# Row maxima by two heads instead of four, clearing transfers issued by ScalarE ahead of attention, and routing places four head places sooner in the last steps

**Profiler page.** One profiled execution on the slowest core, in us unless ns is written; L12 is line 12 of the kernel. 1 busy time (PEld: TensorE's weight loads), 2 busy tenths in 40 slices (PEclk: granted clock), 3 DMA queues, 4 the chain that ended last, 5 costly groups with the idle time before them and its releaser, 6 DMA issues.

```text
span 811.1 us, 15518 instructions
## 1 busy us (share of the span) xinstructions
PE 555.9 (69%) x3937; PEld 447.5 (55%) x3937; DVE 624.2 (77%) x1687; ACT 435.8 (54%) x735; POOL 347.8 (43%) x392
## 2 busy tenths in 40 slices
PE   2040000147788797978876537999999999999983
PEld 1030000035555464645543327899999999999972
DVE  6789999806757999988777565677877778778588
ACT  3587776034656655557444110667666767677310
POOL 7870000022112245647516565356666666666400
PEclk9999999977999988989878558999999999999996
DMA  8999997087668064563742123656686676556496
GB/s 319 406 418 426 425 427 318 11 129 131 149 103 137 2 120 86 118 88 95 128 127 85 69 97 107 173 175 202 202 248 206 183 225 179 167 177 180 136 419 246
DMA packets 71885, 154.96 MB, mean 191 GB/s; under 512 B 10590, under 2 KB 53909, under 8 KB 67974
## 3 DMA queue, kind: packets, MB, share of 16 engines
q1 hardware_dynamic: 55846, 114.67, 48.9%
q0 software_dynamic: 13056, 36.55, 12.4%
q10 hardware_dynamic: 2942, 3.25, 1.1%
HBM read 153.63 MB, written 45.56 MB: 246 GB/s over the span
## 4 chain that ended last, share of the span: by engine, by line
PE 43%; DVE 27%; DMA 13%; issue 6%; ACT 4%; POOL 3%; SPq 2%; DVEq 0%; ACTq 0%; POOLq 0%
PE pT L1688 17%; DMA ring<-in_table 8%; PE pF L1696 8%; DVE ring L960 7%; PE pS L1678 4%; DVE nmax L1122 4%; DMA ring<-mrows 3%; PE pC L1520 3%; POOL xs L670 3%; PE pF L1471 2%; DVE ring L1457 2%; PE pF L1554 1%; DMA ring<-parts 1%; ACT ring L741 1%; PE pS L1492 1%
## 5 line engine op out<-in xcount | busy, mean ns | idle before, releaser
L719 POOL DMA_INDIRECT ys<-ring x160 | 153.4, 959 | 107.9 <-DVE ring L1411 65.3
L1688 PE MATMUL pT<-ring 128*128 128x128 f32 x1280 | 169.1, 275 | 0.0
L890 ACT ACTIVATE ring<-ring 128x768 f32 x160 | 134.7, 843 | 58.0 <-PE pF L1696 47.0
L1688 PEld LDWEIGHTS pT<-ring 128*128 128x128 f32 x1280 | 155.7, 192 | 0.1
L1122 DVE TENSOR_REDUCE nmax<-pS 128x2 f32<-128x512 f32 x128 | 87.6, 689 | 61.3 <-PE pS L1492 59.2
L670 POOL DMA_INDIRECT xs<-x,slot_u x96 | 93.1, 970 | 85.1 <-DVE slot_u L1287 56.6
L741 ACT ACTIVATE ring<-ring 128x3072 f32<-128x3072 f32 (+3 forms) x36 | 89.6, 2501 | 40.4 <-DMA ring<-in_table 40.2
L960 DVE TENSOR_TENSOR ring<-ring 128x3072 f32<-128x3072 f32 (+3 forms) x32 | 98.7, 3084 | 10.7 <-ACT ring L741 9.8
L1696 PE MATMUL pF<-ring 128*128 128x256 f32 x320 | 96.1, 382 | 0.9 <-DVE ring L1418 0.9
L1411 DVE TENSOR_SCALAR ring<-pF,ring 128x256 f32<-128x256 f32 x160 | 76.8, 480 | 6.1 <-PE pF L1696 0.4
L1471 PE MATMUL pF<-ident,ring 128*128 128x128 f32 x64 | 12.3, 325 | 100.5 <-ACT ring L760 99.6
(11 more groups left out here) (256 smaller groups left out, 1012.1 us busy)
## 6 DMA issues: line engine op xcount, KB each, us to landing
ring<-in_experts SPq DMA_DIRECT2D x160, 384.0 KB
ring<-in_table SPq DMA_DIRECT2D x30, 1536.0 KB, 15.7
ring<-xs SPq DMA_DIRECT2D x160, 137.0 KB
ring<-parts SPq DMA_DIRECT2D x96, 128.0 KB
ring<-ys SPq DMA_DIRECT2D x8, 1536.0 KB, 16.6
xs<-padrow SPq DMA_DIRECT2D x4, 2192.0 KB, 10.2
ys<-ring POOLq DMA_INDIRECT x160
ring<-in_table SPq DMA_DIRECT2D x3, 768.0 KB, 12.2
```

The lines of the kernel that those rows point to most:

```text
L719: pool.indirect_dma_start(ys, bass.IndirectOffsetOnAxis(row_u[:, j:j + 1], 0), y_t[j], None)\
L890: act.activation(stage[j % NSTAGE], w_ring[:, bass.ds(slot, WROW)], ACT.Copy).then_inc(staged_ok, 1)
L1688: ins = pe.matmul(pT[j % 2][:, w * P:(w + 1) * P], stage[j % NSTAGE][:, c * 2 * P + w * P:c * 2 * P + (w + 1) * P], xT_t[j % XBUF][:, c * ...
```

**Starting point.**

| what | before |
|---|---|
| time, median of 3 (lowest to highest) | 818.26 us (815.78 to 820.8) |
| profiled execution: time, span | 812.95 us, 811.1 us |
| busy in the span: PE, DVE, ACT, POOL | 555.9, 624.2, 435.8, 347.8 us |
| 280 to 320 us: busy PE, DVE, ACT, POOL of 40 us | 31.40, 37.83, 21.79, 18.59 us |
| 320 to 360 us: the same | 34.01, 37.47, 23.80, 20.93 us |
| 360 to 400 us: the same | 32.96, 29.21, 22.05, 22.98 us |
| 440 to 480 us: the same | 16.90, 22.79, 8.10, 22.39 us |
| DMA engines, busy share 140 to 160 us, 160 to 200 us | 0.03, 0.76 |
| one clearing transfer (of 4), issue to landing | 9.2 to 14.2 us, median 10.2 |
| first and last of them issued at | 174.4 and 405.7 us |
| copy of a group of maxima (x32), its issue on SyncE | 251 ns, 717 ns |

**Reference program.**

```python
table = jnp.concatenate([quantize_ste(tws[i] * tss[i], TIER_BITS[i]) for i in range(4)], axis=0)
h = jnp.take(table, input_ids, axis=0)
# attention of _layernorm(h), added to h
scores = jnp.einsum('bhqd,bhkd->bhqk', q, k) / jnp.sqrt(jnp.float32(d))
scores = scores + slopes[None, :, None, None] * dist[None, None]
attn = jax.nn.softmax(scores, axis=-1)
ctx = jnp.einsum('bhqk,bhkd->bhqd', attn, v)
# experts of _layernorm(h), added to h
scores = jax.nn.sigmoid(x @ gate_w.T) + gate_bias       # best 4 of 8 groups, then
topk_w, topk_i = lax.top_k(masked_scores, K)            # best 6 of what is left
h = jax.nn.silu(jnp.einsum('th,eih->eti', x, eg_w)) * jnp.einsum('th,eih->eti', x, eu_w)
routed = jnp.einsum('eti,ehi,te->th', h, ed_w, comb)
```

**Patch.** A group of maxima has two heads (`MG`), so a batch has eight groups; group g is transposed at place 2(g + 1), at the end of that place, into a bank of `pC` instead of `pX` and `pY`, and there are four buffers of `mrows` instead of two. The four clearing transfers leave SyncE's list and stand in ScalarE's list, behind the scan and ahead of the first normalisation. From step 7 on the prefix sums, places and weights of batch s - 3 stand at places 3 to 7 instead of 7 to 11. The waits that guard `pX`, `pY` and `pC` follow the new order. The core of the diff:

```diff
@@ -56,14 +56,14 @@
 NPAD = 4
 NOROW = 65536.0
 AHEAD = 2
-MG = 4
+MG = 2
 LAG = 8
 PVW = 4
 NPT = 2 * PVW
 LINKS_A, LINKS_D, LINKS_R = 7, 4, 22
...
-MSLOT = (4, 9, 13, 0)
+MBUF = 4
...
 
-        mrows = [sb(f"mrows{i}", [MG * QT, P], BF16) for i in range(2)]
+        mrows = [sb(f"mrows{i}", [MG * QT, P], BF16) for i in range(MBUF)]
...
         pX, pY = pF
-        p_mT = (pX[:, S:2 * S], pY[:, S:2 * S], pY, pX)
+        p_mT = [pC[:, 0 if (g + 1) * MG < H - PVW else 1, :] for g in range(H // MG)]
...
 
+        def places_at(s):
+
+            return 8 if s < B - 1 else 4
...
 
+        NM = H // MG
+
         def m_group(s, i, later=0):
 
-            if i - later not in MSLOT:
+            slot = i - later
+            if slot % MG or slot < 0:
                 return None
-            g = MSLOT.index(i - later)
-            b = s if i > MSLOT[3] + 1 else s - 1
+            b, g = (s, slot // MG - 1) if slot else (s - 1, NM - 1)
             return (b, g) if on(b) else None
...
                     sp.dma_start(dst[row:row + 1, :], rows_scr[src:src + 1, :]).then_inc(rows_in, 16)
-            def pad(a):
-
-                per = E // NPAD
-                rows = xs.rearrange("(e r) d -> r e d", r=CAP)
-                sp.dma_start(rows[0:P, a * per:(a + 1) * per, :],
-                             padrow[:, :].unsqueeze(1).broadcast_to([P, per, ROW])).then_inc(pad_out, 16)
-
             def move_part(q, w, r):
 
                 to, blocks = ((Qs[q % 2], Q_PARTS), (Ks[q % 2], K_PARTS))[w]
@@ -518,7 +514,7 @@
                         b, g = mg
                         sp.wait_ge(mrows_ok, b * NM + g + 1)
                         sp.dma_start(Qs[b % 2][ROWS_B:ROWS_C, g * MG:(g + 1) * MG, :].rearrange("p h (t q) -> p (h t) q", q=P),
-                                     mrows[g % 2][:, :]).then_inc(max_in[g], 16)
+                                     mrows[g % MBUF][:, :]).then_inc(max_in[g], 16)
...
-                    if i == 2 and s + 1 in PADDING:
-                        if s + 1 == PADDING[0]:
-                            sp.wait_ge(consts_ok, 1)
-                        pad(PADDING.index(s + 1))
...
+            act.wait_ge(consts_ok, 1)
+            pad_per = E // NPAD
+            pad_rows = xs.rearrange("(e r) d -> r e d", r=CAP)
+            for a in range(NPAD):
+                act.dma_start(pad_rows[0:P, a * pad_per:(a + 1) * pad_per, :],
+                              padrow[:, :].unsqueeze(1).broadcast_to([P, pad_per, ROW])).then_inc(pad_out, 16)
...
 
             def maxima(b, g):
                 act.wait_ge(mT_ok, b * NM + g + 1)
-                if g >= 2:
-                    act.wait_ge(max_in[g - 2], (b + 1) * 16)
+                if g >= MBUF:
+                    act.wait_ge(max_in[g - MBUF], (b + 1) * 16)
                 elif b > 0:
-                    act.wait_ge(max_in[g + 2], b * 16)
-                act.activation(mrows[g % 2][:, :], p_mT[g][0:MG * QT, 0:P], ACT.Copy).then_inc(mrows_ok, 1)
+                    act.wait_ge(max_in[g - MBUF + NM], b * 16)
+                act.activation(mrows[g % MBUF][:, :], p_mT[g][0:MG * QT, 0:P], ACT.Copy).then_inc(mrows_ok, 1)
...
@@ -1151,17 +1149,17 @@
                         context(d, 0)
                     if i == 7 and on(a) and a:
                         norm_aggr(ca, a, stats, mv, mv_eps, var_ok, rstd_ok)
-                    if i == 8 and on(r):
+                    if i == places_at(s) and on(r):
                         places(r)
                         slots(r)
-                    if i == 9 and on(r):
+                    if i == places_at(s) + 1 and on(r):
                         top_slots(r)
                         weights(r, 0, 4)
-                    if i == 10 and on(r):
+                    if i == places_at(s) + 2 and on(r):
                         weights(r, 4, 9)
                     if i == 11 and on(d):
                         context(d, 1)
-                    if i == 11 and on(r):
+                    if i == places_at(s) + 3 and on(r):
                         weights(r, 9, QT * TOPK)
                         row_tail(r)
...
@@ -1473,7 +1471,12 @@
                 return ins
 
             def maxima_T(b, g):
-                pe.wait_ge(max_ok, (b * NM + g + 1) * MG)
+                pe.wait_ge(max_ok, b * H + (g + 1) * MG)
+                due(pe, mrows_ok, b * NM + g)
+                if b > 0 and (g + 1) * MG < H - PVW:
+                    pe.wait_ge(ctx_ok, 2 * b - 1)
+                elif b > 0:
+                    pe.wait_ge(ctx_ok, 2 * b)
                 pe.transpose(p_mT[g][0:MG * QT, 0:P], nmax[:, g * MG:(g + 1) * MG, :].rearrange("p h t -> p (h t)"),
                              ident[:, :]).then_inc(mT_ok, 1)
...
@@ -1511,8 +1514,10 @@
                         pe.wait_ge(exp_ok, b * H + h0 + PVW)
                         if h0 == 0:
                             pe.wait_ge(v_done, 2 * (b + 1))
-                        if h0 % (H // 2) == 0 and b > 0:
-                            pe.wait_ge(ctx_ok, 2 * b - (1 if h0 == 0 else 0))
+                        if h0 % (H // 2) == 0:
+                            if b > 0:
+                                pe.wait_ge(ctx_ok, 2 * b - (1 if h0 == 0 else 0))
+                            pe.wait_ge(mrows_ok, b * NM + ((H - PVW) // MG - 1 if h0 == 0 else NM))
...
-                    if i == 0 and on(s - 1):
-                        if s >= 2:
-                            pe.wait_ge(res_ok, 2 * (s - 2) + 1)
-                        else:
-                            pe.wait_ge(qk32_ok, 7)
-                            pe.wait_ge(mrows_ok, 1)
-                        maxima_T(s - 1, 3)
...
-                    if i == 4 and on(s):
-                        if not on(q):
-                            pe.wait_ge(mrows_ok, s * NM)
-                        maxima_T(s, 0)
                     if i in (6, 10) and on(d):
                         pe.wait_ge(ctx_ok, 2 * d + (1 if i == 6 else 2))
                         if i == 6:
-                            pe.wait_ge(mrows_ok, min(s * NM + 1, B * NM))
                             if on(q):
                                 pe.wait_ge(qk32_ok, q * 4 + 3)
...
-                    if i == 7 and on(r):
+                    if i == places_at(s) - 1 and on(r):
                         pe.wait_ge(sel_ok, r + 1)
...
-                    if i == 9 and on(s):
-                        if not on(q):
-                            pe.wait_ge(prefix_used, r + 1)
-                        maxima_T(s, 1)
...
-                    if i == 13 and on(s):
-                        if on(q):
-                            pe.wait_ge(v_done, 2 * (q + 1))
-                        if on(x):
-                            pe.wait_ge(esig_ok, x + 1)
-                        maxima_T(s, 2)
...
+                    if mg := m_group(s, i):
+                        maxima_T(*mg)
```

More of the change, by code:

```diff
@@ L454, in tile_values @@
                      for v in values[m * RING:(m + 1) * RING]] for m, k in enumerate(ks)]
-        NM = H // MG
-        PADDING = (1, 2, 3, 8)
-        assert len(PADDING) == NPAD
         @block.sync
@@ L863, in step @@
                                        ACT.Exp).then_inc(exp_ok, 1)
-            act.wait_ge(consts_ok, 1)
             act.wait_ge(bias_ok, 1)
@@ L1533, in step @@
                             pe.wait_ge(res_ok, 2 * (s - 1))
[L1534 to L1537, removed]
+                        elif s >= 0:
+                            pe.wait_ge(v_done, 2 * (s + 1))
                         else:
@@ L1544, in step @@
                             pe.wait_ge(xT_ok, q + 1)
-                            if s >= 1:
-                                pe.wait_ge(mrows_ok, s * NM)
-                            elif s == 0:
-                                pe.wait_ge(qk32_ok, 3)
+                            if s >= 2:
+                                pe.wait_ge(res_ok, 2 * (s - 2) + 1)
+                            elif s >= 0:
+                                pe.wait_ge(qk32_ok, 4 * s + 3)
                             else:
@@ L1563, in step @@
                         if i == 6:
-                            pe.wait_ge(mrows_ok, min(s * NM + 1, B * NM))
                             if on(q):
                                 pe.wait_ge(qk32_ok, q * 4 + 3)
+                            else:
+                                pe.wait_ge(res_ok, 2 * (s - 2) + 1)
                         elif on(x):
@@ L1599, in step @@
                             pe.wait_ge(v_done, q * 2 + 1)
-                            if on(s):
-                                pe.wait_ge(mrows_ok, s * NM + 2)
                         elif on(r):
@@ L1616, in step @@
                         if not on(q):
[L1617 to L1620, removed]
+                            pe.wait_ge(prefix_used, r + 1)
                         for t in range(QT):
@@ L1638, in step @@
                         if t == 1:
-                            if on(s):
```

(5 more changed lines are left out.)

**After the run.** Change in run time: -1.5%.

| kernel | median us (lowest to highest, executions) | ratio to before, 95% interval | granted clock, lowest to highest |
|---|---|---|---|
| before | 819.53 (814.47 to 832.01, 10) | 1 | 0.890 to 0.923 (the 25 of the first set below) |
| changed | 806.07 (797.05 to 808.9, 10) | 0.9849 (0.9806 to 0.9891) | 0.921 to 0.938 |

The changed kernel is 13.5 us faster by the medians. Medians here take all executions; the ratios leave out those that are over 1.5% above the fastest of their kernel. The profiled executions differ by less, 812.95 and 807.25 us (spans 811.1 and 805.4 us), so one pair of traces does not hold the whole difference: the changed kernel's executions also lie closer together.

What follows compares the result with a forecast made beforehand. The prediction took VectorE to set attention's pace from 280 to 400 us, idle partly for score matmuls. Gains of 9 + 2 + 7 = 18 us, less about 4 us, gave 818 - 14 = 804 us, between 795 and 815.

Steps and rivals of the forecast that it cites:

- The routing places, said to give 4 + 3 = 7 us: End of routing: scatters four head places sooner free the sixth batch's power, 4 us; weights in the next step, 3 us.
- The two-head groups, said to give 9 us: Attention: TensorE's wait for maxima rows vanishes, VectorE waits less for scores; at most 11.0 us per 120 us, put at 9.
- fall on engines with some room: Attention: the 32 added transposes, copies and transfers of the two-head groups were said to find room on their engines.
- The clearing transfers, said to give 2 us: Ahead of attention, DMA engines nearly idle: moving all four there spares the first scores' parts transfer (6.77 us); 2 us.
- its strongest way to the other side: Four transfers fill ScalarE's queue, landing during first parts transfers; 32 extra copies and transposes delay every step's exponentials: about 824 us.
- The 4 us taken off for the added work and overlaps: Whole kernel: about 4 us subtracted from the 18 us sum for added work and for gains that overlap.

Runs made afterwards that it cites:

- the first set: The unchanged kernel before, executed beside the first four follow-up kernels: 822.27 us (812.41 to 838.53, 25 executions).

**Why the prediction was right or wrong.**

The prediction was 804 us, a gain of 14 us, between 795 and 815; measured were 806.07 us against 819.53 us, a gain of 13.5 us, ratio 0.9849 (0.9806 to 0.9891). The total came out, but not every term of its sum.

**The main cause** is twofold. The routing places four head places sooner save 5 to 8 us: with them put back the changed kernel took 813.37 us instead of 806.07, and with them added to the two-head groups alone the ratio to before went from 0.9957 to 0.9891, which is 5.4 us. The two-head groups save about 3.5 us by the ratio and 8.0 us by the medians (814.30 us alone, against 822.27), because they take away more than half of the wait of TensorE for maxima rows (5.3 us of 12.1 left), after which the clock sometimes stays low. The clearing transfers save nothing that could be told from zero (818.55 us alone, ratio 0.9981, 0.9931 to 1.0032).

**The routing places, said to give 4 + 3 = 7 us: right, with the mechanism.** The prediction said that GpSimd's scatters of one batch held back the power (the -1/2 power of the next batch's variances), and ScalarE and the last exponentials behind it, and that weights stood behind a context. In the trace after, the powers at 437.43 and 461.16 us (441.95 and 467.87 before) wait for VectorE's statistics and no longer for scatters (the first of them by 0.26 us only), and the first scatters of step 7 come 16.7 us after its first maximum instead of 23.9. Counted from that maximum the first power comes 6.9 us sooner and the second 9.1 us, so the split was nearer 7 + 2 than 4 + 3. The stretch from the first maximum of batch 7 to the last slots shrank from 83.9 to 74.7 us; with the places alone put back it was 79.9 us. Part of the rest goes with the last clearing transfer, which no longer runs beside step 7: with the four transfers back in their places the changed kernel took 76.5 us there.

**The two-head groups, said to give 9 us: the mechanism right in part, the term too large.** The prediction said that TensorE's wait for maxima rows should vanish and that VectorE, which sets the pace, would then wait less for scores. The first wait fell from 12.1 to 4.8 us over attention, and it did not vanish: TensorE now waits 15.0 us for VectorE's maxima at the transposes of the groups. VectorE's wait for scores fell from 11.0 to 3.3 us in 280 to 400 us, but steps 2 to 6 gained only 4.1 us in the traces. The term was sized from that stretch as if its 11.0 us were spread over it. 9.5 of them lie in its last 40 us and 1.5 in the 80 us ahead, where VectorE was busy for over 37 of every 40 us already.

The step that failed is that the added transfers "fall on engines with some room". It is true of their busy time, but not of their place in the lists: in the first step the third small group stands ahead of the second split of the keys on ScalarE and of the parts of the next batch on SyncE. With the two-head groups alone SyncE issued those parts at 192.52 us instead of 189.71, and the step took 2.0 us longer. In the changed kernel it was 197.44 us and 4.8 us; the difference came with the early clearing transfers, as with those put back the step took 27.3 us instead of 29.8.

**What no term held: the clock.** In the kernel before, 25 executions spread from 812.41 to 838.53 us, and the granted clock from 0.918 down to 0.890 with them. Between the two levels of the clock, full and half, that is 2 x (1 - 0.918) x 812 = 133 us at half clock in the fastest and 2 x (1 - 0.890) x 839 = about 184 us in the slowest: 51 us more at half clock, 26 us more time. Two traces show such a stretch. With only the clearing transfers moved TensorE was idle for 3.61 us until a maxima row landed, then the granted clock was 0.50 for over 12 us on end (1.2 GHz, against 2.4 GHz) with TensorE busy throughout, and step 1 took 36.1 us instead of 30.1. With only the routing places moved it was a wait of 2.73 us, again over 12 us at 0.50, and a step 3 of 40.1 us instead of 34.1. When TensorE no longer had to wait for these rows at all (a constant in place of the maxima, which were still computed but sent to memory) the kernel took 801.95 us beside 819.12 us, its four executions within 1 us of each other, at a clock of 0.924 in every one. With the two-head groups alone they lay within 811.45 and 817.61 us. So the wait cost about 12 us by the ratio (0.985) and 17 us by the medians, and the change removes a part of it. The Trainium skill, TensorE: Matmul & The Clock Gate, section "HAM oscillation — how this bites in real kernels", describes waits of TensorE for a DMA after which its clock is gated down and the next work starts at the low clock; the trace with the 3.61 us wait agrees. Its example has about 1.67 us of low clock behind each wait; here it was over 12 us. Why such a wait ends in a long stretch in one execution and not in another no run here shows: in the profiled execution of before the wait in step 1 was 2.07 us and the clock stayed at 1.00 behind it, and behind a wait of 3.16 us at 393 us it was back at 1.00 less than 7 us later.

**The clearing transfers, said to give 2 us: the step failed.** The prediction counted on two things: that the first transfer would no longer slow the parts transfer that the first scores wait for, and that DMA engines nearly idle ahead of attention make the move free. The first came true in part: with the clearing transfers alone moved that parts transfer took 4.44 us instead of 6.77, but in the changed kernel's trace it took 7.14 us, and no run shows why. The second left out the issuing engine. The transfers were issued back to back, and ScalarE stood 2.0, 7.1 and 12.0 us in the last three issues, until 158.96 us, though the power that it waits for had begun at 155.95 us. The first normalisation came at 159.44 us instead of 157.76 and the first maximum 2.0 us late. This is the first half of what the prediction named as its strongest way to the other side, and it cost 2 us and not the gain. Against a trace of the changed kernel with the transfers put back, step 0 was 2.5 us longer too, and only 1.8 us came back from step 7 on; the times show neither (806.07 us, and 807.07 with them put back).

**The 4 us taken off for the added work and overlaps** stand for these losses (2.0 ahead of attention, 4.8 in step 0), which are larger. That the total fits so closely is in part luck: the groups' term was too large, the clearing term had the wrong sign in the trace, and the clock's share, which the sum did not have, stands against them. The two traces, neither with a long stretch at half clock, differ by 5.7 us only, the medians by 13.5.

**What to carry to other kernels.**

Ask of each added small operation where it stands in the in-order lists and what stands behind it, not whether the engine has room: here a third small group alone put off transfers that it had nothing to do with by 2.8 us, and by 7.7 us where something else had made it late. An idle wait of TensorE in the middle of dense work can cost more than its own length, because the clock after it can be low (a wait of 3.61 us, a step 6 us longer); look at several executions and their granted clocks, since one trace may hold no such stretch. Work for GpSimd that later steps stand behind pays when moved ahead, as long as the engine then waits for its inputs and not for its own queue.

**What the runs showed of the hardware.**

Four clearing transfers of 2192 KB issued by ScalarE one after the other took 0.41 to 12.0 us each to issue (median 4.8) and 10.3 to 26.8 us to land; the same transfers issued by SyncE in different steps took 437 to 585 ns to issue and 9.2 to 14.2 us to land. So ScalarE stood still in three of its four issues, as the view of that line shows for the changed kernel:

```profile
L752 ACTq DMA_DIRECT2D xs<-padrow x4: 410/4815/12004, 136.8 to 147.0; - x4
...
DMA to landing us min/median/max: 10.3/22.0/26.8
```

VectorE's subtraction of 128x512 fp32 took 1.52 us each of the five times in the traces of before and after that an element-wise operation of GpSimd ran beside it, and 0.69 us the eleven other times. And the scatter of a whole kernel, 26 us of 820, can hang on one wait in a step, of 0.5 to 3.2 us in the trace of before.
